# Layer norms with the inverse deviation spread directly, tables loaded at a stage's start, and matmuls of constants in the norms' waits

**Trace summary.** One profiled execution on the slowest core, in us unless ns is written; L12 is line 12 of the kernel. 1 busy time (PEld: TensorE's weight loads), 2 busy tenths in 40 slices (PEclk: granted clock), 3 DMA queues, 4 the chain that ended last, 5 costly groups with the idle time before them and its releaser, 6 DMA issues. The chain is left out here.

```text
span 700.4 us, 15293 instructions; the slowest of 8 cores (693.0 to 700.4 us)
## 1 busy us (share of the span) xinstructions
PE 596.7 (85%) x5514; PEld 517.5 (74%) x5514; DVE 509.1 (73%) x692; ACT 370.2 (53%) x522; POOL 388.3 (55%) x242
## 2 busy tenths in 40 slices
PE   6868989999998999999999996867887677788576
PEld 4538979999887999999999994635754455366365
DVE  3975999999999999999999975555735553262525
ACT  4275565568555666666666742536636333343234
POOL 2149989899987999999999970011011121001210
PEclk8779999999999999999999997788987567577677
DMA  8000000000000000000000002800000000710000
GB/s 253 30 1 1 2 2 1 1 2 1 2 1 2 2 2 1 3 1 2 1 2 1 2 2 70 290 1 1 1 15 1 2 4 3 229 71 2 2 1 15
DMA packets 2520, 18.00 MB, mean 26 GB/s; under 512 B 784, under 2 KB 1168, under 8 KB 1936
## 3 DMA queue, kind: packets, MB, share of 16 engines
q1 hardware_dynamic: 2448, 17.03, 7.5%
HBM read 16.77 MB, written 0.26 MB: 24 GB/s over the span
## 5 line engine op out<-in xcount | busy, mean ns | idle before, releaser
L666 PE MATMUL l_banks<-l_vs,l_wgt_t 128*128 128x88 f32 x2304 | 349.9, 260 | 9.7 <-DVE l_picked L898 9.1
L666 PEld LDWEIGHTS l_banks<-l_vs,l_wgt_t 128*128 128x128 f32 x2304 | 345.0, 192 | 14.4 <-issue 13.8
L648 PE MATMUL l_banks<-cst,l_wgt 128*128 128x128 f32 x1152 | 312.7, 273 | 2.7 <-POOL l_wgt L800 2.7
L800 POOL TENSOR_TENSOR l_wgt<-l_hx,l_hy 128x1024 f32<-128x1024 f32 x144 | 302.3, 2120 | 22.0 <-PE l_banks L648 18.3
L740 ACT ACTIVATE l_wgt_t<-l_banks 128x1024 f32<-128x1024 f32 x144 | 147.6, 1025 | 125.5 <-PE l_banks L666 121.7
L648 PEld LDWEIGHTS l_banks<-cst,l_wgt 128*128 128x128 f32 x1152 | 203.2, 177 | 3.9 <-issue 3.9
L898 DVE TENSOR_TENSOR l_picked<-l_banks,l_pick 128x704 f32<-128x704 f32 x144 | 126.8, 881 | 26.5 <-PE l_banks L666 26.5
L904 DVE TENSOR_REDUCE l_core<-l_picked 128x8 f32<-128x792 f32 x128 | 123.2, 963 | 0.0
L722 ACT ACTIVATE l_hx<-l_hx 128x768 f32<-128x768 f32 x48 | 40.3, 840 | 16.5 <-DVE l_hx L870 16.5
L870 DVE TENSOR_TENSOR l_hx<-l_om,cst 128x768 f32<-128x768 f32 x32 | 48.3, 1512 | 0.0
L727 ACT ACTIVATE l_hx<-l_hx 128x768 f32<-128x768 f32 x48 | 40.2, 837 | 0.3
(11 more groups left out here) (325 smaller groups left out, 842.1 us busy)
## 6 DMA issues: line engine op xcount, KB each, us to landing
bands<-in_bands SPq DMA_DIRECT2D x1, 6144.0 KB, 23.5
conv<-in_conv SPq DMA_DIRECT2D x1, 4096.0 KB, 18.6
late<-in_late SPq DMA_DIRECT2D x1, 2496.0 KB, 15.1
conv<-in_conv SPq DMA_DIRECT2D x1, 1024.0 KB, 6.2
cst<-in_cst SPq DMA_DIRECT2D x1, 876.5 KB, 10.1
x<-in_x SPq DMA_DIRECT2D x2, 256.0 KB, 3.6
early<-in_early SPq DMA_DIRECT2D x1, 344.0 KB, 5.3
rows<-in_rows SPq DMA_DIRECT2D x1, 344.0 KB, 7.5
```

The source lines that it names most:

```text
L648: last = pe.transpose(flip[n % 2][:, p, :], wgt[:, n % 3, p].rearrange("t r x -> t (r x)"), const(cst, "ident"))
L666: last = pe.matmul(val[n % 2][:, p, 0:SC], wgt_t[:, n % 2, p, :], vs[:, g].rearrange("p c k -> p (c k)"), start=True, stop=True)
L800: pool.tensor_tensor(wgt[:, n % 3], hx[:, i % 2, u * UP:(u + 1) * UP, :].unsqueeze(2).broadcast_to([P, UP, STRIP, W]), hy[:, i % 2, u * UP ...
```

**Starting point.**

| | before |
|---|---|
| median of 3 runs | 699.77 us (698.5 to 699.95) |
| the profiled execution | 701.91 us, span 700.4 us on the slowest core |
| spans of the 8 cores | 693.0 to 700.4 us |
| busy share of the span: PE, PEld, DVE, ACT, POOL | 85%, 74%, 73%, 53%, 55% |
| mean granted TensorE clock of the slowest core | 0.878 |
| the loop of 144 units, us 42 to 425: PE, DVE, POOL busy | 363.9, 347.7, 348.0 of 383.0 us, clock 0.99 |
| norm ahead of layer 2's MLP, us 601 to 611: PE busy | 9.5 of 10.0 us, clock 0.50 |

**Task.**

```python
def ln(x, g, b):
    m = x.mean(-1, keepdims=True)
    v = ((x - m) ** 2).mean(-1, keepdims=True)
    return (x - m) / jnp.sqrt(v + EPS) * g + b
...
# layer 0: deformable convolution (16 groups, 9 points each), then an MLP
m = jax.nn.softmax((x1 @ mask_w + mask_b).reshape(B, H, W, G, P), axis=-1)
core = dcnv3_core(xproj, offset, m)     # bilinear samples times m, summed over the points
xh = xh + core @ out_w + out_b
xh = xh + gelu(ln(xh, ln2_g, ln2_b) @ mlp_w1 + mlp_b1) @ mlp_w2 + mlp_b2
# layer 1: global attention; layer 2: ln, window attention, then the same kind of MLP
# layer 3: ln, patch attention, then the same kind of MLP
```

**Modification.** The diagonal and the matrix of ones are gone: a column of reciprocals, broadcast over 128 columns, is now the stationary operand, with the identity as the moving one, once for each tile of 128 tokens. A one-column activation at the start of a norm or an attention has the function table loaded there, and another ahead of a Gelu. In the four norms of whole blocks TensorE also runs one, two and three fp32 matmuls of constants with N=512, behind the centring, the variances and the spreads; their result, in bank 7, isn't read. In the loop the distances along x are cut in two pieces, both on VectorE, and for tiles 2 to 7 the softmax's shares are divided once ahead of use, in place of one division of the sums per half tile. The splits of the MLP weights stand at other units.

```diff
     def spreads(self, pe, n):
-        pe.wait_ge(self.diag_ready, n + 1)
-        pe.matmul(self.spread[n], const(self.cst, "ones"), self.diag[:, n, :], start=True, stop=True).then_inc(self.spread_ready, 1)
+        pe.wait_ge(self.rstd_ready, n + 1)
+        for i in range(self.tiles):
+            last = pe.matmul(self.spread[n][:, i * TILE:(i + 1) * TILE], self.rstd[:, n, i:i + 1].broadcast_to([P, P]), const(self.cst, "ident"), start=True, stop=True)
+        last.then_inc(self.spread_ready, 1)
+
+    def keep_busy(self, pe, count):
+        for _ in range(count):
+            pe.matmul(self.idle, const(self.cst, "centre"), self.cst[:, 0:CH], start=True, stop=True)
...
+    def table(self, act, func, of):
+        act.activation(self.sb(f"table_{func.name}", [P, 1])[:, :], of, func)
...
-    def diagonal(self, dve, n):
+    def inverse(self, dve, n):
         dve.wait_ge(self.std_ready, n + 1)
         dve.reciprocal(self.rstd[:, n, :], self.std[:, n, :]).then_inc(self.rstd_ready, 1)
-        shape = [P, self.tiles, TILE]
-        dve.wait_ge(self.rstd_ready, n + 1)
-        dve.tensor_tensor(self.diag[:, n, :].rearrange("p (i t) -> p i t", t=TILE), const(self.cst, "ident").unsqueeze(1).broadcast_to(shape),
-                          self.rstd[:, n, :].unsqueeze(2).broadcast_to(shape), ALU.mult).then_inc(self.diag_ready, 1)
...
     # on_pe; "loaded" is None in the norms of whole blocks
             self.centre(pe, n)
+        if loaded is None:
+            self.keep_busy(pe, 1)
         for n in range(self.count):
             self.variance(pe, n)
+        if loaded is None:
+            self.keep_busy(pe, 2)
         for n in range(self.count):
             self.spreads(pe, n)
+        if loaded is None:
+            self.keep_busy(pe, 3)
 
     def on_act(self, act, *gains_wait):
+        if not gains_wait:
+            self.ph.table(act, ACT.Sqrt, const(self.cst, "ident", 0, 1))
...
                 norm.on_act(act)
+                ph.table(act, ACT.Gelu, const(cst, "ident", 0, 1))
...
     # conv_layer
-PIECES = 3
+PIECES = 2
...
-                def distance_x(i):
-                    at = (PIECES - 1) * PP
-                    pool.wait_ge(om_read, len(Located.TILES[0]) if part(i) == 1 else NT)
-                    pool.tensor_tensor(hx[:, i % 2, at:], points(om, i, 0, at, PP).unsqueeze(2).broadcast_to([P, PP, W]),
-                                       const(cst, "iota_x").unsqueeze(1).broadcast_to([P, PP, W]), ALU.subtract).then_inc(dx_last_ready, 1)
...
+        def shares():
+            dve.wait_ge(self.rtotal_ready, count)
+            dve.tensor_tensor(by_group, by_group, rtotal.unsqueeze(3).broadcast_to(list(by_group.shape)), ALU.mult).then_inc(self.share_ready, 1)
...
-                    elif u == 1 and i:
+                    elif u == 1 and i and part(i - 1) == 1:
                         normalize_points(i - 1)
...
-                        elif u == 4:
+                        elif u == 6:
                             which_strip(i + 1)
...
-                normalize_points(2 * NT - 1)
...
     # global_projections; the window and the patch attention have the same line with const(cst, "ident", 0, 1)
             def _(act):
+                ph.table(act, ACT.Exp, column(vecs, "L1_bq"))
```

More of the change, by code:

```diff
@@ L105 @@
     NROW += _k
-CST = [("ident", P), ("mean", 1), ("centre", P), ("ones", P), ("grid_x", GP), ("grid_y", NT * GP), ("iota_x", W), ("iota_r", STRIP),
+CST = [("ident", P), ("mean", 1), ("centre", P), ("grid_x", GP), ("grid_y", NT * GP), ("iota_x", W), ("iota_r", STRIP),
        ("iota_s", NS), ("pair", 2), ("half1", NH2), ("half2", NH2), ("vhead1", NH2 * C // 2), ("vhead2", C // 2),
@@ L130, in constants @@
     put("centre", np.eye(P) - 1.0 / C)
-    put("ones", np.ones(P))
     gx = (p % W)[:, None, None] + np.repeat(lin, K0)[None, None, :] + np.zeros((1, G, 1))
@@ L214, in __init__ @@
     def __init__(self, ph, banks, count, source, result, gain, shift, cst, func=ACT.Identity, size=CH, tag="", scratch=None):
+        self.ph = ph
+        self.idle = banks[:, 7, :]
         self.count, self.size, self.source, self.result, self.gain, self.shift, self.cst, self.func = count, size, source, result, gain, shift, cst, func
@@ L219, in __init__ @@
         self.var = [banks[:, count + n, 0:self.tiles] for n in range(count)]
-        self.squares, self.diag = scratch or LayerNorm.scratch(ph, count, size)
+        self.squares = scratch or LayerNorm.scratch(ph, count, size)
         self.std = ph.sb(tag + "std", [P, count, self.tiles])
         self.rstd = ph.sb(tag + "rstd", [P, count, self.tiles])
-        names = ("centred", "squared", "var_ready", "std_ready", "rstd_ready", "diag_ready", "spread_ready", "gained", "scaled", "done")
-        (self.centred, self.squared, self.var_ready, self.std_ready, self.rstd_ready, self.diag_ready, self.spread_ready,
+        names = ("centred", "squared", "var_ready", "std_ready", "rstd_ready", "spread_ready", "gained", "scaled", "done")
+        (self.centred, self.squared, self.var_ready, self.std_ready, self.rstd_ready, self.spread_ready,
          self.gained, self.scaled, self.done) = (ph.sem(tag + s) for s in names)
@@ L228, in scratch @@
     def scratch(ph, count, size=CH):
-        return ph.sb("squares", [P, count, size]), ph.sb("diag", [P, count, size])
+        return ph.sb("squares", [P, count, size])
     def centre(self, pe, n):
@@ L299, in on_dve @@
         for n in range(self.count):
-            self.diagonal(dve, n)
+            self.inverse(dve, n)
         for n in range(self.count):
@@ L431, in __init__ @@
         self.top, self.total, self.rtotal = (ph.sb(s, [P, NT, G]) for s in ("top", "total", "rtotal"))
-        names = ("k_scaled", "k_bounded", "k_raised", "k_rounded", "row_ready", "top_ready", "less_top", "exp_ready", "total_ready", "rtotal_ready")
+        names = ("k_scaled", "k_bounded", "k_raised", "k_rounded", "row_ready", "top_ready", "less_top", "exp_ready", "total_ready", "rtotal_ready", "share_ready")
         (self.k_scaled, self.k_bounded, self.k_raised, self.k_rounded, self.row_ready, self.top_ready, self.less_top, self.exp_ready,
-         self.total_ready, self.rtotal_ready) = (ph.sem(s) for s in names)
+         self.total_ready, self.rtotal_ready, self.share_ready) = (ph.sem(s) for s in names)
     def views(self, part):
@@ L478, in inverse @@
             dve.reciprocal(rtotal, total).then_inc(self.rtotal_ready, 1)
-        return [scaled, bounded, raised, rounded, row_in_strip, largest, less, sums, inverse]
+        def shares():
+            dve.wait_ge(self.rtotal_ready, count)
+            dve.tensor_tensor(by_group, by_group, rtotal.unsqueeze(3).broadcast_to(list(by_group.shape)), ALU.mult).then_inc(self.share_ready, 1)
+        return [scaled, bounded, raised, rounded, row_in_strip, largest, less, sums, inverse] + [shares] * part
     def exponentials(self, act, part):
@@ L568, in conv_layer @@
         spare = [val[u][:, 0:BP, SC:SC + W] for u in range(2)]
-        names = ("dx_ready", "dx_last_ready", "abs_ready", "hx_ready", "dy_ready", "dabs_ready", "hd_ready", "hy_ready", "pick_ready",
+        names = ("dx_ready", "abs_ready", "hx_ready", "dy_ready", "dabs_ready", "hd_ready", "hy_ready", "pick_ready",
                  "wgt_ready", "flipped", "evacuated", "val_ready", "picked_ready", "group_ready", "normed",
                  "core_flipped", "core_evacuated", "mixed_ready", "added")
-        (dx_ready, dx_last_ready, abs_ready, hx_ready, dy_ready, dabs_ready, hd_ready, hy_ready, pick_ready,
+        (dx_ready, abs_ready, hx_ready, dy_ready, dabs_ready, hd_ready, hy_ready, pick_ready,
          wgt_ready, flipped, evacuated, val_ready, picked_ready, group_ready, normed,
@@ L670, in flip_core @@
                 def flip_core(t, s):
-                    pe.wait_ge(normed, 2 * (t + 1))
+                    if t in Located.TILES[0]:
+                        pe.wait_ge(normed, 2 * (t + 1))
+                    else:
+                        pe.wait_ge(group_ready, 2 * (t + 1) * HG)
                     pe.transpose(spare[s], core[:, t, :], const(cst, "ident").rearrange("p (a x) -> p a x", x=W)).then_inc(core_flipped, 1)
@@ L707, in _ @@
                     norm2.root(act, n)
+                ph.table(act, ACT.Gelu, column(vecs, "L0_dw_b"))
                 for n in range(2):
@@ L717, in size_x @@
                     d = hx[:, i % 2, piece * PP:(piece + 1) * PP]
[L718 to L721, removed]
+                    act.wait_ge(dx_ready, i * PIECES + piece + 1)
                     act.activation(d, d, ACT.Abs).then_inc(abs_ready, 1)
@@ L762, in _ @@
                             hat_y(i + 1)
-                        elif u > 2:
+                        elif 2 < u < 3 + 2 * PIECES:
                             (size_x if u % 2 else hat_x)(i + 1, (u - 3) // 2)
@@ L780, in distance_y @@
```

(31 more changed lines are left out.)

**Estimate beforehand.** The prediction took the loop as bound by TensorE and unchanged; 11.5 us from table loads, 2.8 from diagonals and 1 around the loop, less 4 for matmuls of constants, gave 11 us saved, so 688.5 us, between 682 and 695.

**After the run.** New time over old: 0.9674, so faster.

The changed kernel took 676.91 us (median of 4 runs, 674.72 to 678.37) against 699.86 us for the kernel before on the same chip (median of 4 runs). The ratio is 0.9674, with a 95% interval of 0.9643 to 0.9704: faster, by 23 us.

A forecast was written before the change was run, and what follows sets the result against it.

The forecast's parts named there:

- the loop is bound by TensorE: Loop of 144 units: TensorE sets its pace, VectorE close behind, so its time was taken as unchanged.
- The price of VectorE's operations: Loop: 30 distances of 1152 elements for 30 of 768 cost VectorE at most +23 us, 12 fewer divisions save 13 us.
- The divisions went as priced: Loop: VectorE loses 12 divisions of 1064 ns, priced at -13 us.
- Tables, diagonals and fill: Outside the loop: nine table loads save at most 11.5 us, diagonals 2.8 us, matmuls of constants cost 4 us.
- 1 around the loop: Ahead of the loop and behind it: 1 us gained.
- four loads and diagonals: Four norms: a table load of 1283 ns leaves each chain, and the diagonal saves 0.69 us in each.
- three loads ahead of a Gelu: Before the first Gelu of three MLPs: a table load of 1283 ns each leaves the chain.
- Layer 1's projections: Ahead of layer 1's projections: a ninth table load of 1283 ns that probably counts too.
- The last attention: Before the first Exp of the last attention: one table load of 1283 ns leaves the chain.
- The matmuls of constants: Four norms: six matmuls raise the clock, overrun waits by 1 to 2 us; charged 1 us a norm, 4 us.
- The way to a slower kernel that was named: Four norms: clock stays low, six matmuls delay each by about 4.5 us, giving about 703 us; slower had chance 0.08.

**Why the prediction was wrong: the loop was not bound by TensorE.**

The forecast was 688.5 us (682 to 695), and the kernel took 676.9: the direction was right, the size half of what it became. The step that failed is that the loop is bound by TensorE and so stays unchanged: it got 15 us shorter.

**The loop (forecast 0 us, measured 15).** The main cause of the outcome is that the loop of 144 units was held up by VectorE and GpSimd, and the change took operations of theirs away and moved others to where they take less time. From first to last transpose the loop fell from 371.8 to 356.7 us. With the whole loop as before and the norms as changed it took 371.7 us again, and the kernel 693.4 us at a ratio of 0.9863 where the change reached 0.9674. No single part did it: the third piece of the distances given back to GpSimd alone made the loop 6.9 us longer, the divisions given back to VectorE alone 4.9 us, and VectorE's old order alone (the choice of strips and the splits of the MLP weights in their old places) 6.3 us. TensorE's busy share (95% over the loop, and 148.8 of 150 us in its later part, the highest of all engines) was read as a bound, though matmul records overlap and cover the gaps between them: in the same 150 us it did 2.5% more after the change. The trace of before has a better measure, at the loop's end, where GpSimd's products of weights (start us, length us, core 4) wait for TensorE each time, as VectorE (0.6 us a unit) and ScalarE (1.4 us) do:

```profile
408.87 1.91 POOL L800 TENSOR_TENSOR l_wgt<-l_hx,l_hy 128x1024 f32<-128x1024 f32 x1 [0.48 <-PE l_banks L648]
411.26 1.91 POOL L800 TENSOR_TENSOR l_wgt<-l_hx,l_hy 128x1024 f32<-128x1024 f32 x1 [0.48 <-PE l_banks L648]
413.65 1.91 POOL L800 TENSOR_TENSOR l_wgt<-l_hx,l_hy 128x1024 f32<-128x1024 f32 x1 [0.48 <-PE l_banks L648]
```

One unit takes 2.39 us at TensorE's own pace. 144 units at that pace are some 344 us (an estimate from these rows), 28 less than the loop took before and 13 less than it takes now.

**The price of VectorE's operations (forecast at most +23 us for the larger distances, measured +0.7).** That term scaled 1512 ns by the elements. But 768 elements took 1512 ns in the mean and 1152 took 1533. The tile view of the kernel before shows why, with shortest, median and longest time in ns on core 4:

```profile
L870 DVE TENSOR_TENSOR l_hx<-l_om,cst x32: 951/1677/2446, 37.9 to 393.7; 128x768 f32<-128x768 f32 x32
...
L910 DVE TENSOR_TENSOR l_core<-l_core,l_rtotal x16: 226/1131/1133, 89.0 to 429.8; 128x64 f32<-128x64 f32 x16
...
L898 DVE TENSOR_TENSOR l_picked<-l_banks,l_pick x144: 820/878/892, 60.1 to 427.0; 128x704 f32<-128x704 f32 x144
L904 DVE TENSOR_REDUCE l_core<-l_picked x128: 957/962/970, 65.7 to 428.7; 128x8 f32<-128x792 f32 x128
```

The division of 64 columns takes 226 ns at 429.8 us, when GpSimd has ended, and 1131 in the loop, where GpSimd is at work: some 0.9 us of it is waiting. The Trainium skill ("SBUF — State Buffer", section "SBUF: two separate sides") has VectorE's instructions with two SBUF inputs and GpSimd's that read SBUF share one pair of ports, locked for a whole instruction. The trace agrees: distances and divisions, with two inputs in SBUF, spread from 951 to 2446 and from 226 to 1133 ns, while the picks (one input in PSUM) and the sums (one input) keep to 820 to 892 and 957 to 970 beside the same GpSimd. After the change the distances took 1347/1399/2620 ns, so the median lies within 0.1 us of the shortest: the larger operation waits less. Hence the number of such operations and the place of each count, beside their elements: the same elements in three operations per half tile on VectorE, with none on GpSimd, took 61.2 us in place of 49.0, and the loop 365.6 (with ScalarE's passes in more pieces too). The divisions went as priced (17.0 to 4.5 us). The choice of strips had no term: in its new place it takes 18.4 us of VectorE in place of 32.0.

**Tables, diagonals and fill (forecast 11.3 us: 14.3 for loads and diagonals, 1 around the loop, less 4 for the matmuls of constants, the fill; measured 9.6 us, 4.8 to 14.3, by the ratio of the kernel with only the loop put back, and 14 us outside the loop in the traces, median core).** This sum came out near, but by luck, as two errors cancel. The four norms, up to the first Gelu or the first projection, were to gain 7.7 us (four loads and diagonals, three loads ahead of a Gelu, less the fill) and gained 3.5, 50.1 to 46.6; the window norm even got 1.0 us longer. The rest was to gain 3.6 us, and gained 7 behind the loop and some 2 ahead of it. The early loads themselves worked: the first Gelu of the MLPs now starts 1.0 to 1.1 us behind its first product, where it was 2.3 to 3.0, and layer 2's squares 2.1 us behind the start of the centring, where it was 3.4. Layer 1's projections got shorter by 0.6 us or less, not by 1.3. The last attention got shorter by 3.5 us on core 4 (26.8 to 23.3), where one load of 1.3 was forecast; its granted clock went from 0.68 to 0.94.

**The matmuls of constants (forecast +1 us a norm).** The clock did rise behind the centring, as forecast: in layer 2's norm on core 4 variances and spreads took 1.97 and 1.95 us in place of 3.54 and 3.76. The overrun was there too: in that norm the spreads began 2.0 us after their reciprocal was ready. But what faster variances returned inside the norms did not nearly pay for it. Without the six matmuls the four norms were 7.5 us shorter, 3.8 of it in the window norm, though in layer 2's norm on core 4 variances and spreads took 3.41 and 3.76 us again; the other stages behind the loop were 5 us longer, and the kernel reached a ratio of 0.9614 where it has 0.9674 with them. So the 4 us charged are near the net cost, but the norms lose about twice as much, and the return comes in the stages behind them, where the forecast had none. The way to a slower kernel that was named, a clock that stays low, did not come up.

**What stays open.** The divisions given back alone, and the distances in three pieces all on VectorE, cost only in the first 200 us of the loop; the third piece on GpSimd and VectorE's old order cost in the later part as well, the latter without a full GpSimd. What sets the pace in each part is therefore argued from these runs and not shown instruction by instruction. The softmax of tiles 2 to 7 and the splits of the MLP weights stand in the earlier part too, on VectorE; whether they make it more sensitive was not tried, nor what ScalarE's 32 operations fewer are worth.

**What to carry to other kernels.**

Where three engines are each busy over 90% of a loop, none may be taken as the bound from its share: find a stretch where the others wait for one engine each time and take its pace from there (2.39 us a unit here), and compare the shortest and the median time of one instruction, since a wide gap (226 against 1131 ns here) is waiting that a smaller count or another place can remove. Price a VectorE instruction with two SBUF inputs beside a busy GpSimd by its number and its place in the order as well as by its elements. Fill for the clock has to be measured apart from what it is shipped with, and over the stages behind it too: here it cost 7.5 us in the norms, gave back 5 behind them, and brought no gain that was seen.

**What the runs showed of the hardware that was not expected.**

Moving one VectorE instruction of 792 elements by two units of the loop changed its median from 2091 to 1038 ns, with nothing else changed but the places of six weight splits. And the last attention of the kernel, in which no fill stands, took 26.2 to 26.8 us before at a granted clock of 0.68 to 0.77 (8 cores), 23.3 to 25.0 after at 0.83 to 0.94, and 23.3 to 25.6 without the fill at 0.72 to 0.94. In these three executions, fill several stages earlier thus goes with a higher clock there. Not all of the gain is the clock's: 26.2 us at 0.77 before stand against 24.5 at 0.76 without the fill, so about 1.7 of the 3.5 us came at a like clock, where the earlier table load is the nearest reason, though no run puts it back alone.
